# A transformer block with routed experts: shared expert first, and weighted rows added into three sums per token by indirect writes

## What was changed

The shared expert now runs before the blocks: its result times the gate is added to x1 in HBM. The routing weight travels in the row beside the index. The scale of the evacuation applies it, and GpSimd's indirect writes add the rows into three tables of one row per token (block c into table c mod 3), which the attention stage has set to zero. Index and weight are read from the input buffer where they lie, so the copies of the indices go, there are seven input buffers, and a buffer is loaded again when its block's writes have landed. The tail loads three sums, x1 and the gate. Pads of 16 experts are written beside the shared expert, and those of the others from the block loop. Some small tiles move into parts of `wres` that are not yet in use.

```diff
 # attention, for each batch, ahead of the store of h2
+for acc in acc_dram:
+    sp.dma_start(acc[bass.ds(n4.n * S, S)].rearrange("(t p) d -> p t d", p=P), padt[:, 0:D].unsqueeze(1).broadcast_to([P, TT, D]))\
+        .then_inc(s["consts_stored"], 16)
...
-v.tensor_tensor(wk_all[:, bass.ds(n5.n * TT, TT)], top[:, :, 0:TOPK],
+v.tensor_tensor(rows[:, n5.p, :, :, WKC], top[:, :, 0:TOPK],
                 kinv[:].unsqueeze(2).broadcast_to([P, TT, TOPK]), ALU.mult)
...
-AHEAD = 8
-XB, YB, IB = 4, 3, 8
+AHEAD = 12
+XB, YB = 7, ACCS
...
 # sync: before the blocks
+for n in range(B):
+    if n in (1, 3, 5):
+        load_w((n + 1) // 2)
+    pad(n)
+    if n + 2 < B:
+        load_h(n + 2)
+    if 1 <= n < B - 1:
+        load_gate(n + 1)
...
 # sync: load of block j
-ge(sp, s["xT_ready"], j - XB + 1)
-ge(sp, s["ids_done"], j - XB + 1)
+if j >= XB:
+    sp.wait_ge(y_stored[(j - XB) % YB], 16 * TT * ((j - XB) // YB + 1))
 sp.dma_start(xin[:, j % XB], xs_dram[bass.ds(at * SB, SB)].rearrange("(i q) c -> q i c", q=P))\
     .then_inc(x_loaded[j % XB], 16)
...
 # sync: the tail, batch n
-sp.dma_start(yk[:, n % 3], yk_dram[n * S * TOPK:(n + 1) * S * TOPK]
-             .rearrange("(i q k) c -> q i (k c)", q=P, k=TOPK)).then_inc(yk_loaded[n % 3], 16)
+for i in range(ACCS):
+    sp.dma_start(acc[:, n % LB, i].rearrange("p (t d) -> p t d", t=TT),
+                 acc_dram[i][n * S:(n + 1) * S].rearrange("(t q) d -> q t d", q=P))\
+        .then_inc(acc_loaded[n % LB], 16)
...
 # gpsimd: the writes of block c
-pool.wait_ge(s["ids_done"], c + 1)
 for i in range(TT):
-    g.indirect_dma_start(out=yk_dram,
-                         out_offset=bass.IndirectOffsetOnAxis(ap=ids[:, c % IB, i:i + 1], axis=0),
-                         in_=y_sb[:, c % YB, i], in_offset=None, bounds_check=TOK * TOPK - 1,
-                         oob_is_err=False).then_inc(y_stored[c % YB], 16)
+    g.indirect_dma_start(out=acc_dram[c % ACCS],
+                         out_offset=bass.IndirectOffsetOnAxis(ap=xin[:, c % XB, i, IDC:IDC + 1].bitcast(U32), axis=0),
+                         in_=y_sb[:, c % YB, i], in_offset=None, bounds_check=TOK - 1,
+                         oob_is_err=False, compute_op=ALU.add).then_inc(y_stored[c % YB], 16)
...
 # scalar: evacuation of block c
 ge(act, y_stored[c % YB], 16 * TT * (c // YB))
-a.activation(y_sb[:, c % YB], ps_y[c % 2][:], ACT.Copy).then_inc(s["y_done"], 1)
+for i in range(TT):
+    ins = a.activation(y_sb[:, c % YB, i], ps_y[c % 2][:, i], ACT.Copy,
+                       scale=xin[:, c % XB, i, WKC:WKC + 1])
+ins.then_inc(s["y_done"], 1)
...
 # vector: the shared expert's gate, ahead of the blocks
+v.tensor_tensor(gated[n % 2], ps_y[n % 2][:], gb_in[n % 2].unsqueeze(1).broadcast_to([P, TT, D]), ALU.mult)\
+    .then_inc(s["shared_gated"], 1)
...
 # vector: the tail
-for k in range(TOPK):
-    if k:
-        dve.wait_ge(s["t_acc"], n * (TOPK - 1) + k)
-    for i in range(TT):
-        ins = v.scalar_tensor_tensor(
-            out=acc[:, n % 2, i], in0=yk[:, n % 3, i, k * D:(k + 1) * D],
-            scalar=wk_all[:, TT * n + i, k:k + 1],
-            in1=acc[:, n % 2, i] if k else ps_y[n % 2][:, i], op0=ALU.mult, op1=ALU.add)
+v.tensor_tensor(total, part[:, 0], part[:, 1], ALU.add).then_inc(s["summed"], 1)
+dve.wait_ge(s["summed"], 3 * n + 1)
+v.tensor_tensor(total, total, part[:, 2], ALU.add).then_inc(s["summed"], 1)
+dve.wait_ge(s["summed"], 3 * n + 2)
+v.tensor_tensor(sums[:, n % 2], sums[:, n % 2], gb[:, n % LB].unsqueeze(1).broadcast_to([P, TT, D]), ALU.mult)\
+    .then_inc(s["summed"], 1)
```

More of the change, by code:

```diff
@@ L32 @@
 RW = 264
-IDC = D
+IDC, WKC = D, D + 1
+ACCS = 3
 EPS = 1e-5
@@ L108, in attention @@
 def attention(nc, x, cT, wmod, wqT, wkT, wvT, woT, bq, bk, bv, bo, spiral, helix, gate_w, h2_dram, x1_dram, modr_dram,
-              xs_dram, qk_dram, max_dram, ident, padt, wk_all, base, run):
+              xs_dram, acc_dram, qk_dram, max_dram, ident, padt, base, run):
     ctx = ExitStack()
@@ L1023, in _, with ffn @@
             steps(pe.Fori, step, loop_begins, loop_ends)
-def ffn(nc, wall, h2_dram, x1_dram, modr_dram, xs_dram, yk_dram, ident, padt, wk_all, base, run, out):
+def ffn(nc, wall, h2_dram, x1_dram, modr_dram, xs_dram, acc_dram, ident, padt, base, run, out):
     ctx = ExitStack()
@@ L1064, in ffn, with spare, carve @@
         pad_at = sb("pad_at", [1, E], I32)
+        def spare(e, letters, shape):
+            n = int(np.prod(shape))
+            return wres[:, e, 0:n].rearrange(f"p ({' '.join(letters)}) -> p {' '.join(letters)}",
+                                             **dict(zip(letters, shape)))
+        ws = [wres[:, E - 1 - r, 0:WCOL] for r in range(2)]
+        h_in = [spare(E - 3 - i, "ks", (KD, S)) for i in range(2)]
+        x1_in = [spare(E - 5 - i, "td", (TT, D)) for i in range(2)]
+        gated = [spare(E - 7 - i, "td", (TT, D)) for i in range(2)]
+        x1_out = [spare(E - 9 - i, "td", (TT, D)) for i in range(2)]
+        gb_in = [spare(E - 11 - i, "d", (D,)) for i in range(2)]
+        one_e, cnt, nb, cum, past, nbp = [wres[:, E - 13, i * E:(i + 1) * E] for i in range(6)]
         flat = wres[:].rearrange("p e c -> p (e c)")
         taken = [0]
-        def carve(shape, dt=F32):
+        def carve(shape):
             n = int(np.prod(shape[1:]))
-            part = flat[0:shape[0], taken[0]:taken[0] + n].bitcast(dt)
+            part = flat[0:shape[0], taken[0]:taken[0] + n]
             taken[0] += n
@@ L1076, in carve @@
                                   **dict(zip(letters, shape[1:])))
[L1078 to L1084, removed]
+        acc = carve([P, LB, ACCS, TT * D])
+        xt = carve([P, LB, TT, D])
+        gb = carve([P, LB, D])
+        sums = carve([P, 2, TT, D])
         o_sb = carve([P, 2, TT, D])
@@ L1101, in ffn, with group_of @@
         h_loaded = [sem(f"h_loaded{i}") for i in range(2)]
-        yk_loaded = [sem(f"yk_loaded{i}") for i in range(3)]
+        gate_loaded = [sem(f"gate_loaded{i}") for i in range(2)]
+        shared_stored = [sem(f"shared_stored{i}") for i in range(2)]
+        acc_loaded = [sem(f"acc_loaded{i}") for i in range(LB)]
         out_stored = [sem(f"out_stored{i}") for i in range(2)]
         block = ctx.enter_context(nc.Block())
-        def group_of(e):
-            return [e0 <= e < e1 for e0, e1 in GROUPS].index(True)
+        def group_of(e, groups=GROUPS):
+            return [e0 <= e < e1 for e0, e1 in groups].index(True)
@@ L1109, in expert, with token_rows, load_h, load_gate @@
         def expert(e):
             return wres[:, bass.ds(e, 1)].rearrange("p a (h c) -> p (a h) c", h=2)
+        def token_rows(dram, n):
+            return dram[n].rearrange("(i q) c -> q i c", q=P)
         @block.sync
         def _(sp):
-            for g, (e0, e1) in enumerate(GROUPS):
+            for r in range(2):
+                sp.dma_start(ws[r], wall[E + r]).then_inc(s["ws_loaded"], 16)
+            def load_h(n):
+                ge(sp, s["xlo_done"], n - 1)
+                sp.dma_start(h_in[n % 2], h2_dram[:, :, n * S:(n + 1) * S].rearrange("k p c -> p k c"))\
+                    .then_inc(h_loaded[n % 2], 16)
+            def load_gate(n):
+                ge(sp, s["shared_gated"], n - 1)
+                ge(sp, s["shared_summed"], n - 1)
+                sp.dma_start(gb_in[n % 2], modr_dram[n, 2 * D:3 * D].partition_broadcast(P))\
+                    .then_inc(gate_loaded[n % 2], 16)
+                sp.dma_start(x1_in[n % 2], token_rows(x1_dram, n)).then_inc(gate_loaded[n % 2], 16)
+            def load_w(g):
+                e0, e1 = GROUPS[g]
@@ L1115, in _, with pad @@
                 sp.dma_start(wres[:, e0:e1, WCOL:2 * WCOL], wall[e0:e1].rearrange("j p c -> p j c"))\
                     .then_inc(w_loaded[g], 16)
[L1118 to L1123, removed]
+            def pad(e):
+                at = sp.value_load(pad_at[0:1, e:e + 1], min_val=e * ER, max_val=e * ER + TOK)
+                sp.dma_start(xs_dram[bass.ds(at, SB)].rearrange("(i q) c -> q i c", q=P),
+                             padt[:].unsqueeze(1).broadcast_to([P, TT, RW]))\
+                    .then_inc(pads_stored[group_of(e, PADS)], 16)
@@ L1133, in load @@
                 sp.dma_start(xin[:, j % XB], xs_dram[bass.ds(at * SB, SB)].rearrange("(i q) c -> q i c", q=P))\
                     .then_inc(x_loaded[j % XB], 16)
-            sp.wait_ge(s["tab_ready"], 2)
-            pads(0, 8)
+            load_h(0)
+            load_h(1)
+            load_gate(0)
+            load_gate(1)
+            load_w(0)
+            sp.wait_ge(s["tab_ready"], 2)
+            for n in range(B):
[6 more added lines that the diff above has]
+                    load_gate(n + 1)
@@ L1138, in _ @@
             for j in range(N):
-                if 8 + 4 * j < E:
-                    pads(8 + 4 * j, 12 + 4 * j)
                 load(j)
+                if B + j < E:
+                    pad(B + j)
+            for i in range(2):
```

(204 more changed lines are left out.)

236 lines of the change are left out of this document (61 added, 175 removed).

## The program it belongs to

```python
h = _layernorm(x) * (1 + cb) + sb                      # 4096 tokens x 256
scores = sigmoid(h @ gate_w)                           # 32 experts
topk_w, topk_i = top_k(scores, 6)
topk_w = topk_w / (sum(topk_w) + 1e-20)
act = silu(einsum('td,edf->tef', h, wg)) * einsum('td,edf->tef', h, wu)    # f = 96
routed = einsum('tef,efd,te->td', act, wd, combine)    # combine holds topk_w at topk_i
shared = silu(h @ sg) * (h @ su) @ sd                  # 192 wide
x = x + gb * (routed + shared)
```

## Baseline

| | |
|---|---|
| median of 3 runs | 1385.29 us (1383.33 to 1385.69) |
| profiled execution, its own time | 1390.39 us |
| its span in the trace | 1388.7 us, mean granted TensorE clock 0.797 |
| busy over the span | PE 71%, VectorE 63%, ScalarE 42%, GpSimd 55% |
| attention stage | up to about 780 us |
| first loads of the expert stage | 779.9 us |
| DMA between 770 and 800 us | 0.68 of the 16 engines, 252 GB/s |

### One profiled run, no edit

The page is one execution under the profiler, slowest core; times in us unless marked ns, Lnnn a source line. Parts: engine busy times, 40 slices in busy tenths (PEclk is TensorE's granted clock), DMA queues, the critical chain, the costliest instruction groups (busy, mean ns, idle before and its releaser), DMA issues. The chain is left out here.

```text
span 1388.7 us, 25729 instructions
## 1 busy us (share of the span) xinstructions
PE 983.5 (71%) x7037; PEld 879.3 (63%) x7037; DVE 871.9 (63%) x2081; ACT 588.0 (42%) x1248; POOL 764.5 (55%) x1057
## 2 busy tenths in 40 slices
PE   4367887777878887777851017888999999856653
PEld 4356666666766676666541017788998999746653
DVE  5134565655665566565652206997887778649998
ACT  1234454545444445443320105666666666522220
POOL 4222236556565655655477104888888888822332
PEclk9667887887776777876665557999999999968886
DMA  5334444544455444445222595445555555357774
GB/s 132 96 102 115 129 121 143 157 152 153 146 163 152 142 153 154 149 147 159 95 94 98 220 314 180 145 156 177 179 173 175 184 177 177 88 196 272 255 264 151
DMA packets 137041, 223.35 MB, mean 161 GB/s; under 512 B 18367, under 2 KB 109673, under 8 KB 132844
## 3 DMA queue, kind: packets, MB, share of 16 engines
q1 hardware_dynamic: 110156, 165.74, 39.7%
q0 software_dynamic: 21408, 51.18, 9.9%
q10 hardware_dynamic: 5376, 5.25, 1.1%
HBM read 130.59 MB, written 98.10 MB: 165 GB/s over the span
## 5 line engine op out<-in xcount | busy, mean ns | idle before, releaser
L1421 PE MATMUL ps_gu<-x_hi,gu_s 128*96 128x256 f32 x1272 | 283.7, 308 | 62.9 <-DVE act L1402 54.9
L1188 POOL DMA_INDIRECT yk_scratch<-y_sb,ids x254 | 272.4, 1073 | 69.7 <-issue 52.5
L678 DVE TENSOR_REDUCE mx<-ps 128x2 f32<-128x512 f32 x256 | 175.0, 685 | 202.5 <-PE ps L882 202.2
L351 POOL DMA_INDIRECT xs_scratch<-rows,slot_u x192 | 191.7, 998 | 117.0 <-issue 102.6
L1421 PEld LDWEIGHTS ps_gu<-x_hi,gu_s 128*96 128x96 f32 x1272 | 202.5, 178 | 65.5 <-issue 50.7
L519 ACT ACTIVATE pt<-ps 128x512 f32<-128x512 f32 x256 | 151.4, 597 | 180.1 <-PE ps L892 134.9
L1421 PE MATMUL ps_gu<-x_lo,gu_s 128*96 128x256 f32 x636 | 189.6, 298 | 0.0
L892 PE MATMUL ps<-q_st,k_st 80*128 80x256 f32 x512 | 143.7, 371 | 51.0 <-DMA q_st<-max_scratch 50.2
L882 PE MATMUL ps<-k_st,q_st 80*128 80x256 f32 x512 | 140.5, 364 | 28.0 <-issue 22.0
L892 PEld LDWEIGHTS ps<-q_st,k_st 80*128 80x128 f32 x512 | 102.4, 248 | 78.7 <-DMA q_st<-max_scratch 49.0
L1435 PE MATMUL ps_x<-ident,xin 128*128 128x128 f32 x508 | 82.5, 286 | 79.8 <-DMA xin<-xs_scratch 66.2
(11 more groups left out here) (192 smaller groups left out, 2167.6 us busy)
## 6 DMA issues: line engine op xcount, KB each, us to landing
xin<-xs_scratch SPq DMA_DIRECT2D x127, 264.0 KB
wres<-yk_scratch SPq DMA_DIRECT2D x16, 1536.0 KB, 6.9
q_st<-qk_scratch SPq DMA_DIRECT2D x64, 256.0 KB
k_st<-qk_scratch SPq DMA_DIRECT2D x64, 256.0 KB
xs_scratch<-padt SPq DMA_DIRECT2D x33, 264.0 KB, 2.9
qk_scratch<-qk_hi SPq DMA_DIRECT2D x64, 128.0 KB
qk_scratch<-qk_lo SPq DMA_DIRECT2D x64, 128.0 KB
wres<-in_wall SPq DMA_DIRECT2D x1, 5120.0 KB, 27.5
```

Of the source, the lines that this page charges most:

```text
L351: g.indirect_dma_start(out=xs_dram, out_offset=bass.IndirectOffsetOnAxis(ap=slot_u[:, n.p, j, k:k + 1], axis=0), in_=rows[:, n.p, j, k], i ...
L678: v.tensor_reduce(mx[:, :, h], ps1[h % 2][:], axis=AX.X, op=ALU.max).then_inc(s["max_done"], 1)
L1188: g.indirect_dma_start(out=yk_dram, out_offset=bass.IndirectOffsetOnAxis(ap=ids[:, c % IB, i:i + 1], axis=0), in_=y_sb[:, c % YB, i], in_o ...
L1421: ins = t.matmul(out, a, b, start=start and i == 0, stop=stop and i == len(terms) - 1)
```

## On the chip

Slower: a run takes 25.5% more time than it did.

The changed kernel takes 1739.06 us (1737.74 to 1743.54, 4 runs) against 1385.49 us: a ratio of 1.255 (95% interval 1.250 to 1.260). The forecast of slower holds; 1490 us, with 1570 us as the upper end, was far too low.

| stretch | before, us | after, us | difference | forecast |
|---|---|---|---|---|
| attention, up to the expert stage's first load | 779.9 | 816.5 | +36.6 | 0 |
| from there to the first write | 68.7 | 190.6 | +121.9 | +45 |
| first to last write, 127 blocks | 374.0 | 657.5 | +283.5 | +140 |
| tail | 166.1 | 73.3 | -92.8 | -80 |
| span | 1388.7 | 1737.9 | +349.2 | +105 |

The account below looks back on a forecast made before the run. The prediction took the expert loop to set most of the stage, slowed by the new buffer wait: 1385 + 140 (loop) + 45 (shared expert) - 80 (tail) = 1490 us, slower. Range 1410 to 1570 us.

Parts of the forecast that it names:

- the mechanism: Expert loop: an input buffer is free only when its block's writes have landed, leaving three TensorE steps to its next use.
- the terms of that chain: Expert loop: evacuation 1.4, two writes 2.3, gap 0.3, landing 1.9, load 2.9, handovers 0.2, step 2.65: 11.35 us per three blocks.
- the add: Expert loop: adding write estimated to land between 1.9 and 4.8 us; 4.05 us per block taken instead of the chain's 3.8.
- TensorE's step: Expert loop: 2.65 us of TensorE work per block, added to the chain's 8.7 us.
- the start of the expert stage: Before the first write: shared expert, 36 matmuls per batch where a block has 18, beside pads and weights, about 45 us more.
- attention: Attention, up to the expert stage's first load: no term in the prediction's sum, a forecast difference of 0.
- the tail: After the last write: about 23 MB left at 248 GB/s, 92 us, taken as 85 us, a gain of 80 us.

## Review

### Why the prediction was wrong in its size, and right in its direction

The main cause of the 349 us is the loop over the 127 expert blocks: 374.0 us before, 657.5 us after, 283.5 us more. Two parts of the change make it so. An input buffer is free only when its block's rows have landed in HBM, and the rows are written by adding. With both taken back in the changed kernel the loop took 360.8 us. With plain writes (a row replaces what is there, so the sums are not formed) and the wait kept it took 566.5 us, and with adding writes and the buffers freed early 479.3 us: the wait alone costs 206 us, the add alone 118 us.

- Right: the mechanism. The prediction said that a freed buffer is three TensorE steps away from its next use, and that landing, load and one step have to fit into these three. The trace shows it: bursts of three blocks, 16.07 us from burst to burst in the turn that was read.
- Wrong in size, and the step of the prediction that failed: the terms of that chain, put at 11.35 us for three blocks (3.8 us per block, 4.05 us with an allowance for the add). That made the loop 140 us longer, where 283.5 us were measured. Measured in one burst: TensorE's step 5.0 us in place of 2.65 us; the two writes 3.4 us in place of 2.3 us, since an adding write holds GpSimd for 1.54 us in place of 0.98 us; from the down product's end to the next write 2.0 us in place of 1.4 us and 0.2 us for handovers; landing 2.4 us in place of 1.9 us; load 3.3 us in place of 2.9 us. The sum is 16.1 us, 5.4 us per block in that burst and 5.18 us over the loop.
- The largest of these misses is TensorE's step. The prediction took it at the clock of a loop without pauses, though its own chain puts pauses into it. In the burst that was read, the step behind the pause was granted 0.50 of the clock. Over the loop, the steps behind the 40 long pauses took 4.8 us (median), the others 2.7 us; as an estimate from these rows, the slow steps are about 78 us of the loop's 283.5 us. No run changed the clock alone. Shorter pauses did not mend it: with plain writes they were 3.6 us long (median) in place of 5.5 us, and 32 of 34 steps behind them still took 3.7 to 5.0 us.
- Wrong in size: the add. It was allowed a quarter of a microsecond per block, in the landing only. It costs mainly at two places: GpSimd's instruction, twice per block, and the time from its issue to the landing (median 3.8 us against 2.7 us with plain writes). The loads beside it land in 3.1 us against 2.8 us. With the buffers freed early GpSimd's two writes were the next limit, 3.77 us per block.
- Wrong: the start of the expert stage, forecast 45 us longer and measured 122 us longer. The prediction named 36 matmuls per batch, pads and weights, and gave no working; at the old loop's rate (93.8 us for 778 matmul records) the 576 added matmuls alone are 69 us. And matmuls do not set this stretch, since TensorE is busy 113 of its 191 us. A ring of waits does, 9.8 us per batch: VectorE multiplied a batch's shared result by its gate only after its work on the h of the batch three later, and the next load of h stood in the queue behind loads that wait for the sum with that gate. With the gate put ahead of that work alone, this stretch fell from 190.6 to 147.4 us and the time from 1739 to 1702 us. What holds the rest stays open.
- Left out: attention, 36.6 us longer. The diff's three stores of zeros per batch were put at nothing, without a reason. In the kernel before, with these stores alone added, the expert stage's first load came 34.6 us later and the time rose by 2.5%: they hold the queue of the loads, and the loads of x come late (VectorE waits 66 us for them in place of 29 us).
- Right: the tail, 93 us shorter where 80 us were forecast. The forecast took the old tail's 248 GB/s; the new one moves 296 GB/s.

Nearly all of the miss of 249 us is so accounted for: 144 us too little for the loop, 77 us for the start and 37 us for attention, less 13 us for a tail that came out shorter than forecast.

That the buffers could not simply be loaded again is in the code: index and weight are read from them late. The wait that keeps one table's writes apart is in the code too: a block's rows are evacuated only when the writes of the block three before, which went to the same table, have landed. The Trainium skill, "DMA: Bandwidth & Descriptors", section "Rules for kernel authors", says why such a wait is needed: an accumulating DMA reads its destination and writes it later, and another write in between is lost, so the earlier one's semaphore has to be waited for. No run here lets two additions to the same row overlap, so none shows the loss.

Behind a pause of 5.9 us the granted clock was 0.50 for one step, in the 5.2 us after that 0.90, and in the loop without pauses 1.00. This agrees with the Trainium skill, "TensorE: Matmul & The Clock Gate", Part 1, which says that the throttled state is the default and that activity releases it.

### What to carry to other kernels

Before a buffer's release is moved to a later event, count the steps from that event back to the buffer's next use, and put everything between into the sum: landing, load, handovers, and the step at the clock that it gets behind a pause. Two small copies that take the late-read values out of the buffer were worth 178 us of the loop here. They do not make the change pay: with them the kernel still takes 1561.59 us, 12.5% more than before, since the adding writes, the start and the zero stores cost more than the 93 us that the tail gains. Ask of each new transfer in a queue what stands behind it: stores that nobody waits for soon cost 35 us because loads came late.

### What the runs showed of the hardware

- An indirect write that adds is dear: 1.54 us on GpSimd in place of 0.98 us for 128 rows of 1 KB, and three times the DMA time per byte. Queue rows of 1100 to 1300 us (packets, MB, share of the 16 engines), changed kernel and the one with plain writes:

```profile
q0 software_dynamic: 10843, 8.58, 35.7%
```

```profile
q0 software_dynamic: 4224, 10.09, 14.0%
```

  That is 0.357 x 200 / 8.58 = 8.3 us per MB against 2.8 us per MB.
- Issuing a store can hold the queue's engine for long. The store of h stands behind the three stores of 256 KB in the changed kernel and takes 5.8 us (median), where it took 0.41 us before; the longest of those stores took 8.4 us itself. Issues of the store of h (ns min/median/max, then first and last start in us), before and after:

```profile
L306 SPq DMA_DIRECT2D h_scratch<-h x16: 383/411/1383, 164.6 to 732.0; - x16
```

```profile
L311 SPq DMA_DIRECT2D h_scratch<-h x16: 372/5790/7126, 164.7 to 768.5; - x16
```
